# Second layer of a four-layer kernel: which weight tiles are split, which engine makes their low parts, and when the joins run

**Profile.** How to read it: one execution, slowest core, us unless ns; L and a number is a source line. 1 busy time by engine, 2 the same in 40 slices (tenths; PEclk the granted TensorE clock), 3 DMA queues, 4 the chain that set the end, 5 groups by cost and what they waited for, 6 DMA issues and landing times. The chain is left out here.

```text
span 458.7 us, 11111 instructions; the slowest of 8 cores (455.2 to 458.7 us)
## 1 busy us (share of the span) xinstructions
PE 391.7 (85%) x3864; PEld 332.3 (72%) x3864; DVE 363.8 (79%) x949; ACT 297.4 (65%) x958; POOL 257.2 (56%) x228
## 2 busy tenths in 40 slices
PE   3887967799995899967998997998898899779996
PEld 3845657766774898857887787888787796776665
DVE  2756292748669797998989999999987899858796
ACT  1135524436751389856869889789889898628462
POOL 0000023501332199998988788787898899913643
PEclk9899895788999799987788999999999999989999
DMA  7999981059992699999999999999999999998001
GB/s 189 326 333 331 323 278 46 4 163 287 305 326 66 170 293 333 335 344 300 332 340 335 306 335 335 334 305 315 322 328 331 333 317 328 334 337 287 4 2 46
DMA packets 37723, 122.24 MB, mean 266 GB/s; under 512 B 7442, under 2 KB 7954, under 8 KB 37412
## 3 DMA queue, kind: packets, MB, share of 16 engines
q1 hardware_dynamic: 34434, 120.45, 80.6%
q10 hardware_dynamic: 3234, 1.09, 1.1%
HBM read 120.99 MB, written 0.52 MB: 265 GB/s over the span
## 5 line engine op out<-in xcount | busy, mean ns | idle before, releaser
L1698 PE MATMUL g_bank<-g_low_XH,ring 128*128 128x128 f16 x768 | 97.7, 227 | 13.7 <-DVE g_low_acc L1429 11.1
L1429 DVE SCALAR_TENSOR_TENSOR g_low_acc<-g_bank,g_low_ST,g_low_acc 128x128 f32<-128x128 f32 x380 | 101.9, 338 | 5.8 <-PE g_bank L1699 4.5
L1699 PE MATMUL g_bank<-g_low_XL,ring 128*128 128x128 f16 x768 | 97.7, 227 | 0.0
L1698 PEld LDWEIGHTS g_bank<-g_low_XH,ring 128*128 128x128 fp8e4 x768 | 77.7, 102 | 19.1 <-issue 14.8
L1699 PEld LDWEIGHTS g_bank<-g_low_XL,ring 128*128 128x128 fp8e4 x768 | 78.2, 102 | 1.5 <-issue 1.3
L1378 POOL TENSOR_TENSOR g_low_acc<-g_low_acc,g_z 128x512 f32<-128x512 f32 (+1 forms) x54 | 67.4, 1247 | 10.5 <-ACT g_z L1590 4.8
L253 POOL TENSOR_TENSOR WL<-ring,WH 128x512 fp32r<-128x512 f32 x25 | 34.3, 1386 | 68.4 <-ACT WH L244 66.3
L1429 DVE SCALAR_TENSOR_TENSOR g_acc_o<-g_bank,g_low_STO,g_acc_o 128x128 f32<-128x128 f32 x248 | 66.2, 340 | 1.7 <-PE g_bank L1699 1.6
L1698 PE MATMUL g_bank<-g_CH,ring 128*128 128x128 f16 x512 | 60.8, 219 | 4.3 <-ACT g_z L1590 2.1
L1590 ACT ACTIVATE g_z<-g_bank,g_low_ST 128x128 f32<-128x128 f32 x204 | 57.8, 455 | 7.1 <-PE g_bank L1699 7.0
L1699 PE MATMUL g_bank<-g_low_CL,ring 128*128 128x128 f16 x512 | 60.7, 219 | 0.0
(11 more groups left out here) (326 smaller groups left out, 832.8 us busy)
## 6 DMA issues: line engine op xcount, KB each, us to landing
ring<-in_g_stream SPq DMA_DIRECT2D x160, 512.0 KB, 11.5
ring<-in_m_stream SPq DMA_DIRECT2D x26, 512.0 KB, 19.4
ring<-in_f_stream SPq DMA_DIRECT2D x24, 512.0 KB, 19.2
ring<-in_a_stream SPq DMA_DIRECT2D x8, 512.0 KB, 16.8
residual<-in_x SPq DMA_DIRECT2D x4, 256.0 KB, 6.0
early<-in_a_read SPq DMA_DIRECT2D x1, 1024.0 KB, 11.1
early<-in_m_read SPq DMA_DIRECT2D x1, 1024.0 KB, 8.7
early<-in_g_scale_rows SPq DMA_DIRECT2D x1, 768.0 KB, 6.9
```

The costliest lines, as they stand in the source:

```text
L1429: dve.scalar_tensor_tensor(out=dst, in0=src, scalar=scale, in1=dst, op0=ALU.mult, op1=ALU.add)\
L1698: pe.matmul(y, codes[:, c], high, start=True, stop=False)
L1699: mm = pe.matmul(y, codes[:, c], low, start=False, stop=True)
```

**Timings so far.**

| | before |
|---|---|
| median of 3 runs | 465.71 us (461.16 to 469.86) |
| the profiled execution's own time | 460.48 us |
| its span, slowest of 8 cores (455.2 to 458.7) | 458.7 us |
| TensorE matmul (PE) busy | 391.7 us (85%) |
| VectorE (DVE) busy | 363.8 us (79%) |
| ScalarE (ACT) busy | 297.4 us (65%) |
| GpSimd (POOL) busy | 257.2 us (56%) |
| low part of one tile (line L253), median of VectorE, of GpSimd | 684 ns, 1297 ns |
| mean granted TensorE clock, cores | 0.935 to 0.950 |

**Reference program.**

```python
x = x + xattn(layernorm(x), ...)   # layers "a" (attention) and "m" (gated MLP)
x = x + attn(layernorm(x), ...)    # layer "g", 4-bit codes
x = x + ffn(layernorm(x), ...)     # layer "f", base weights and routed low rank

# layer m, per token, H=512, C=4, M=2048
mlp_in = rat_read(hidden, read_w, gamma, beta, 2)   # sums over C, a norm, scale and bias
g_in, u_in = mlp_in[..., :H], mlp_in[..., H:]
gate = einsum('bli,oi->blo', g_in, mlp_in_w[0])
up = einsum('bli,oi->blo', u_in, mlp_in_w[1])
hidden = rat_write(hidden, silu(gate) * up, wod_w, wab_w, ...)
```

**Change tried.** In layer m no tile is direct any more, and VectorE makes every low part: five of the first eight it makes between the steps of the read stage, three behind it. ScalarE makes high parts 2 and 3 between its two reads of the sums, not ahead of them. GpSimd makes no low part in the layer; each join first waits until a given product (tiles 9, 15, 21, 27) is done. Within VectorE's loop the product of gate and up goes ahead of that turn's low part. The load of ScalarE's function table moves from the start of layer m to the end of layer a.

```diff
-POOL_FIRST = {"a": 0, "m": 4, "f": 3}
+POOL_FIRST = {"a": 0, "m": 0, "f": 3}
...
         if name == "m":
-            return t < 8 * M_BLOCKS and t % 3 == 2
+            return False
...
-        return t < POOL_FIRST[name] or t % 3 == 2
+        return t < POOL_FIRST[name] or name != "m" and t % 3 == 2
...
             write.decays(act)
+            act.preload_act_table_set(WAVES)
...
-    JOIN_AT, JOIN_EVERY = 13, 4
+    JOIN_AT, JOIN_EVERY = 9, 6
...
         def _(pool):
-            for n in range(4):
-                st.low(pool, "m", n)
             read.pool(pool)
-            for n in range(4, M_TILES):
-                st.low(pool, "m", n)
-                if JOIN_AT <= n < JOIN_AT + C * JOIN_EVERY and (n - JOIN_AT) % JOIN_EVERY == 0:
-                    cols = slice((n - JOIN_AT) // JOIN_EVERY * FEAT, ((n - JOIN_AT) // JOIN_EVERY + 1) * FEAT)
-                    pool.tensor_tensor(R[:, cols], R[:, cols], H[:, cols], ALU.add).then_inc(joined, 1)
+            for c in range(C):
+                st.wait_used(pool, "m", JOIN_AT + c * JOIN_EVERY)
+                cols = slice(c * FEAT, (c + 1) * FEAT)
+                pool.tensor_tensor(R[:, cols], R[:, cols], H[:, cols], ALU.add).then_inc(joined, 1)
...
             read.copy_x(dve, banks[0:4], 1)
-            read.read_sums(dve, banks[4:8], 1)
+            for n in range(2):
+                st.low(dve, "m", n)
+            read.read_part(dve, banks[4:8], 1)
+            for n in range(2, 4):
+                st.low(dve, "m", n)
+            read.read_part(dve, banks[4:8], 3)
             read.moments(dve)
+            st.low(dve, "m", 4)
             read.scale(dve)
...
-            for n in range(4, PART_SLOTS):
+            for n in range(5, PART_SLOTS):
                 st.low(dve, "m", n)
             for n in range(PART_SLOTS, M_TILES):
-                st.low(dve, "m", n)
-
                 done = n - PART_SLOTS
                 if done % 8 == 7 and done < WOD:
                     units(done // 8)
+                st.low(dve, "m", n)
...
         def _(act):
-            act.preload_act_table_set(WAVES)
             read.copy_x(act, banks[0:4], 0)
-            for n in range(4):
+            for n in range(2):
                 st.high(act, "m", n)
-            read.read_sums(act, banks[4:8], 0)
+            read.read_part(act, banks[4:8], 0)
+            for n in range(2, 4):
+                st.high(act, "m", n)
+            read.read_part(act, banks[4:8], 2)
...
-                        at = 8 * n + 4 * o + k
-                        if st.direct("m", at):
-                            st.direct_product(pe, "m", at, F[o][:, k * P:(k + 1) * P], bank, k == 0, k == 3)
-                        else:
-                            st.product(pe, "m", at, YH[:, 4 * o + k, :], YL[:, 4 * o + k, :], bank, k == 0, k == 3)
+                        st.product(pe, "m", 8 * n + 4 * o + k, YH[:, 4 * o + k, :], YL[:, 4 * o + k, :], bank, k == 0, k == 3)
```

More of the change, by code:

```diff
@@ L386, in read_sums, with read_part @@
         for t in (odd, odd + 2):
[L387 to L391, removed]
-            else:
-                eng.activation(dst, src, ACT.Copy).then_inc(self.read_act, 1)
+            self.read_part(eng, banks, t)
+    def read_part(self, eng, banks, t):
+        eng.wait_ge(self.summed, t + 1)
+        src = banks[t][:, :].rearrange("p (j o h) -> p o j h", j=PIECE, h=32)[:, 0:self.outs]
+        dst = self.Y[:, :, t * P:(t + 1) * P].rearrange("p o (j h) -> p o j h", j=PIECE)
+        if t % 2:
+            eng.tensor_copy(dst, src).then_inc(self.read_dve, 1)
+        else:
+            eng.activation(dst, src, ACT.Copy).then_inc(self.read_act, 1)
     def moments(self, eng):
```

**Effect.** Change in run time: -1.3%.

The kernel after takes 454.9 us (median of 5 runs, 454.44 to 460.36) against 463.66 us for the kernel before in the same comparison: ratio 0.9871, 95% interval 0.9833 to 0.9908, which is 6.0 us (4.3 to 7.7) of 463.66. Both medians include executions in which some cores show a lower granted clock than the others, which the ratio leaves out, so it is smaller than the 8.8 us between the medians. The change makes the kernel faster, by less than 2%. The profiled execution took 454.83 us with a span of 453.0 us; the cores' spans run from 444.6 to 453.0 us.

The account below looks back on a forecast made before the run. It took a VectorE chain to bound the read stage and TensorE the time from the first product; 2.0 + 1.8 + 0.7 - 0.7 = 3.8 us saved gave 462 us, 8 in 10 between 456 and 468 us.

Parts of the forecast that it names:

- The joins lengthen VectorE's scaling, and moving them takes 2.0 us off the chain to the first product.: Read stage: GpSimd's joins slow VectorE's scaling of Y (1490 against 544 ns); moving them behind products saves 2.0 us.
- The early low parts add nothing.: Read stage: early low parts fall into VectorE's waits, one into the wait for GpSimd's square root; nothing added.
- Ten direct tiles cost 1.8 us more than split ones, and that is saved.: Products: a split tile takes 0.69 us, a direct one 0.87 us; ten such tiles save 1.8 us.
- VectorE has room, and stalls beside the moved joins cost 0.7 us.: Behind the read stage: fifteen more low parts put 10.3 us onto VectorE's 27.6 busy of 43; stalls lose 0.7 us.
- Without GpSimd's slow low parts, 0.7 us less waiting behind the products.: Window 96 to 139 us: of 1.3 us TensorE isn't busy, waits for GpSimd's low parts among them, 0.7 us back.
- It passes through.: Behind the changed stages: the summed 3.8 us should pass through, since the stages behind follow in order.

**Why the prediction was right in its direction and too small.**

I predicted a gain of 3.8 us, to 462 us, with 456 to 468 as range, and gave 0.86 to a change within 2%. Measured were 6.0 us (ratio 0.9871, 0.9833 to 0.9908), within 2%, and 454.9 us, just under that range.

The main cause: GpSimd no longer works beside VectorE where TensorE waits for VectorE. In the kernel before, with only its four joins moved behind products, the stretch from the last sum to the first product goes from 9.35 to 7.15 us, and layer m from 82.3 or 82.5 us to 78.9 to 79.8 on three cores with an ordinary clock: about 3 of the 5.1 us. In the new kernel with the joins put back beside the scaling, that stretch goes from 7.5 to 9.7 us and the clock of the product stage from 1.00 to 0.91; layer m still takes only 78.9 to 79.5 us, as the split tiles then gain 1.6 us, which they don't beside moved joins. The second place is the output stage: with seven low parts of the later tiles given back to GpSimd, in an otherwise unchanged new kernel, the stage takes 24.0 to 25.4 us for 19.25 and the kernel 461.9 us, ratio 1.0017 (0.9982 to 1.0052) to the kernel before. Without this second part the whole gain of the kernel is gone; without the first, layer m gains about a third less.

Step by step:

- "The joins lengthen VectorE's scaling, and moving them takes 2.0 us off the chain to the first product." Right. A scaling took 1490 ns beside the joins, 544 without them. With only the joins moved, the stretch from the last sum to the first product took 7.15 us in place of 9.35. In the new kernel it is 7.5; the first product comes 2.2 us earlier there, counted from the layer's first transpose (16.8 us before, 14.6 after), but 0.35 of them lie in the transposes and sums, where the time follows how soon the clock rises. The Trainium skill, in "SBUF — State Buffer", section "SBUF: two separate sides", says that VectorE and GpSimd share one pair of ports under an exclusive lock, which a VectorE instruction with two SBUF inputs or in a two-port mode needs too. The traces agree in size: each scaling lost 0.95 us, each join lasted about 1.3 us, and low parts, which read two inputs, were stretched as well (four of them took 3.59 us beside a join, against 2.49 without one).
- "The early low parts add nothing." Slightly wrong. With the joins moved and no early low part the same stretch took 7.15 us, against 7.5 with them. In that wait VectorE's fifth low part runs from 80.03 us beside GpSimd's addition of epsilon at 80.20, which takes 0.58 us; the addition takes 0.23 us in the kernel with the joins alone moved.
- "Ten direct tiles cost 1.8 us more than split ones, and that is saved." The size is right, the saving isn't there. At full clock TensorE's busy time in the product stage is 25.3 us with the direct tiles put back and 23.5 with all tiles split, but the stage took 25.4 and 25.3 us. Where no join runs beside the products the saving does come: 25.7 us for the stage with split tiles against 27.3 with direct ones, both at a clock of 0.91.
- "VectorE has room, and stalls beside the moved joins cost 0.7 us." This is the step that failed: the stalls cost 1.8 us. I added 10.3 us to 27.6 busy of 43 us and read slack from the sum; the product stage by itself holds 24.65 us of VectorE's work in 25.30, joins' delays included. With joins of eight columns VectorE is still busy 22.51 us, but TensorE waits 0.13, and the stage takes 23.6 us. So the 1.8 us for cheaper passes and the 1.8 us of waits cancel, and together they don't explain why the stage shrank.
- What I left out is what shortened it: TensorE's clock. My window began at 96 us, behind the spell at half clock that ran from 90.7 to 94.2 us on that core. Before, on most cores, TensorE stood idle twice for 0.7 and then for 2.25 us ahead of the first product, and worked behind it at half clock; over the stage the clock was 0.85 to 0.91 on all eight cores. After, one idle stretch of 1.9 us is left; five cores keep 1.00 (25.3 us), and three fall for 3.4 us (0.94, 26.8 to 26.9 us). With matmuls added in those idle stretches of the old kernel, all eight cores kept 1.00 and took 25.0 us for the stage, direct tiles included. The Trainium skill, in "TensorE: Matmul & The Clock Gate", section "What's actually happening", describes a gate that passes fewer pulses after idleness; the rows show its two levels, passes 0.43 us and 0.23 us apart.
- Which cores fall behind the same 1.9 us is, as far as the runs show, luck and not the change's. In every trace with this idle stretch, among cores not at 0.81, those that kept 1.00 are those on which the clock had risen at most 4.1 us behind the layer's first transpose (3.7 to 4.1 us in the new kernel), and it fell where that took 4.2 us or more (4.5 to 4.9 us). What sets the moment of that rise stays open, and with it how many cores gain.
- "Without GpSimd's slow low parts, 0.7 us less waiting behind the products." Right as a net size: TensorE's idle time there fell from 1.31 to 0.58 us. But their price depends on what VectorE has to spare. With VectorE as full as it now is, the same seven low parts cost 4.7 to 6.1 us, by one wait of 2.33 us and 6.8 or 10.2 us at half clock behind it. That it is VectorE's load, and not the new order of its loop, is argued and not shown.
- "It passes through." Right: 5.1 us gained in layer m, and the layers behind, with DMA at 0.99 of its engines in both, took 298.4 and 296.8 us on the median core. The timed 6.0 us and these 5.1 us agree within the interval.

Layer m, then, on a core that keeps its clock (core 1, 82.3 to 77.3 us): 1.9 us from the last sum to the first product, 2.0 us in the product stage, 0.8 us in the output stage, and 0.3 us in the transposes and sums, which are not the change's. The 2.0 us are 2.3 from the clock, as the run with added matmuls shows, less 0.3: against that run the passes are 1.5 us cheaper and the waits 1.8 us longer. Of the forecast's terms, 2.0, 1.8 and 0.7 us came about as large as I said, the 0.7 us of stalls were 1.8, and the 2.3 us of the clock made up for it and more. The timed comparison of single parts was too wide for most of them: the run with the joins alone moved came out at 1.003 (0.9967 to 1.0093) with four cores at a clock of 0.81 in its profile, so its gain is shown in its stages and not in its time. The new order in VectorE's loop and the moved load of the function table were never run alone, and what they bring is not known.

**What to carry to other kernels.**

Count an engine's load in the stage where it must deliver, not over the whole stretch: 38 of 43 us looked like slack, and one stage held 24.65 of 25.30. Two savings can be one: moving the joins alone shortened the product stage by 1.9 us on core 1, the rest of the change without it by 1.6, and both together by 2.0. An instruction on GpSimd costs most beside VectorE work that TensorE waits for; look for a stage in which VectorE has time to spare, and if there is none, the collision only moves. When a wait of TensorE shortens or lengthens, read the granted clock of the stage behind it before crediting the work that was changed in that stage.

**What the runs showed of the hardware.**

- GpSimd's instructions stretch VectorE's: three low parts of VectorE took 4.84 us beside two of GpSimd's and the end of a join, against 1.89 us for three with nothing beside them (in the kernel with joins of eight columns). The other engine is stretched too: GpSimd's two low parts took 3.44 us there, and one took 1.29 us where VectorE was idle or nearly so.
- A wait of 2.33 us of TensorE in the output stage was followed by 6.8 us at half clock on three cores and 10.2 us on five. Of the 4.7 us that the stage grew on core 0, TensorE's idle time makes up 1.9, so the clock cost more than the wait.
- A float32 matmul of the identity leaves two records in the trace, and a direct tile's as well; counts of records are not counts of instructions in the program.
